# XPREV loaded first and taken up by quarters, X later, the small matrix products placed among XPREV's transposes, and layernorm statistics in a simpler form

## The edit

XPREV's first quarter is the first load of GpSimd's queue; identity, A and Bm follow, then the second quarter, `win`, the last two quarters, and `wg` at the end. X's four loads wait on SyncE's queue until XPREV's second quarter has landed. Each quarter of XPREV and X has a semaphore of its own, and VectorE takes each up as it lands. TensorE does one product after each bank of XPREV's transposes, and ScalarE's copies alternate likewise; ScalarE makes `rstd` of the next quarter ahead of the seventh bank of the present one. A tile's mean and variance come from one `bn_aggr` over both halves; before, it was one for each half, and eight small operations joined them. To keep the loads apart the tiles `a_t`, `bm_t` and `alt` keep their memory until XPREV is done.

The core of the diff (semaphores, memory and the later waits on the renamed semaphores are left out; `rstd(4, 0, 16)`, `moments(5, 0, 16)` and so on follow the new form):

```diff
-            e.wait_ge(s.ld_const, 96)
-            for k in range(2, L1 + 1):
-                product(k - 1, PS_mat, t.a_t, t.apow[k - 1])
-            for k in range(1, L1):
-                product(7 + k, PS_mat, t.bm_t, t.apow[k])
-            e.wait_ge(s.mat, 14)
-            for nt in range(2):
-                for m in range(2):
-                    mm = e.matmul(PS_alt[:, m, nt * 128:(nt + 1) * 128],
-                                  t.apow[L1][:, nt, m * 128:(m + 1) * 128],
+            def power(i):
+
+                if i == 0:
+                    e.wait_ge(s.ld_const, 64)
+                if i < 7:
+                    product(i + 1, PS_mat, t.a_t, t.apow[i + 1])
+                elif i < 14:
+                    product(i + 1, PS_mat, t.bm_t, t.apow[i - 6])
+                elif i == 14:
+                    e.wait_ge(s.mat, 14)
+                    for nt in range(2):
+                        for m in range(2):
+                            mm = e.matmul(PS_alt[:, m, nt * 128:(nt + 1) * 128],
+                                          t.apow[L1][:, nt, m * 128:(m + 1) * 128],
+                                          t.ident, start=True, stop=True)
+                    mm.then_inc(s.mm_mat, 1)
+                elif i < 30:
+                    product(i + 1, PS_mat, t.alt, t.alpow[i - 14])
+
+            def transpose_bank(src, tiles, n, hk):
+
+                if n >= 2:
+                    e.wait_ge(s.tr, n - 1)
+                ps = bank(n % 2)
+                for j in range(4):
+                    mm = e.matmul(ps[:, j * 128:(j + 1) * 128],
+                                  src[:, tiles + j, hk * 128:(hk + 1) * 128],
                                   t.ident, start=True, stop=True)
-            mm.then_inc(s.mm_mat, 1)
-            for k in range(2, L2 + 1):
-                product(14 + k, PS_mat, t.alt, t.alpow[k - 1])
+                mm.then_inc(s.mm_tr, 1)
 
             def transposes(src, tiles, n0):
-
                 for hk in range(8):
-                    n = n0 + hk
-                    if n >= 2:
-                        e.wait_ge(s.tr, n - 1)
-                    ps = bank(n % 2)
-                    for j in range(4):
-                        mm = e.matmul(ps[:, j * 128:(j + 1) * 128],
-                                      src[:, tiles + j, hk * 128:(hk + 1) * 128],
-                                      t.ident, start=True, stop=True)
-                    mm.then_inc(s.mm_tr, 1)
-
-            e.wait_ge(s.ld_wattn, 32)
+                    transpose_bank(src, tiles, n0 + hk, hk)
+
+            e.wait_ge(s.ld_ident, 16)
             for q in range(4):
                 e.wait_ge(s.xn, 4 * (q + 1))
-                transposes(t.xpq[q], 0, q * 8)
+                for hk in range(8):
+                    transpose_bank(t.xpq[q], 0, q * 8 + hk, hk)
+                    power(q * 8 + hk)
                 e.wait_ge(s.tr, 8 * (q + 1))
+                e.wait_ge(s.ld_win, 16)
                 for nt in range(2):
...
             mats = t.apow[2:] + t.gmat[1:] + [t.alt] + t.alpow[2:]
-            for j, dst in enumerate(mats):
-                e.wait_ge(s.mm_mat, j + 1)
-                copy(flat(dst), flat(PS_alt if dst is t.alt else PS_mat)).then_inc(s.mat, 1)
-
-            def rstd(run, n):
-                e.wait_ge(s.ln, 2 * run + 1)
-                e.activation(out=t.rstd[:, :n], in_=t.mv[:, :n, 1], func=AF.Ln,
+
+            def rstd(run, c, n):
+
+                e.wait_ge(s.ln, run + 1)
+                e.activation(out=t.rstd[:, c:c + n], in_=t.mv[:, c:c + n, 1], func=AF.Ln,
                              bias=t.eps, scale=1.0).then_inc(s.rstd, 1)
                 e.wait_ge(s.rstd, 2 * run + 1)
-                e.activation(out=t.rstd[:, :n], in_=t.rstd[:, :n], func=AF.Exp,
+                e.activation(out=t.rstd[:, c:c + n], in_=t.rstd[:, c:c + n], func=AF.Exp,
                              bias=0.0, scale=-0.5).then_inc(s.rstd, 1)
 
+            def transposed_bank(dst, n, hk, c0):
+                e.wait_ge(s.mm_tr, n + 1)
+                copy(dst[:, hk, c0:c0 + 512], bank(n % 2)).then_inc(s.tr, 1)
+
             def transposed(dst, n0, n):
-                for i in range(n0, n0 + n):
-                    e.wait_ge(s.mm_tr, i + 1)
-                    grp, hk = (i - n0) // 8, (i - n0) % 8
-                    copy(dst[:, hk, grp * 512:(grp + 1) * 512], bank(i % 2)).then_inc(s.tr, 1)
+                for i in range(n):
+                    transposed_bank(dst, n0 + i, i % 8, i // 8 * 512)
 
             e.wait_ge(s.eps, 1)
-            e.wait_ge(s.ld_small, 80)
+            rstd(0, 0, 4)
             for q in range(4):
-                rstd(q, 4)
                 if q:
                     e.wait_ge(s.mm_up, 2 * q)
-                transposed(t.xnpT[:, :, q * 512:(q + 1) * 512], q * 8, 8)
+                for hk in range(8):
+                    if hk == 6 and q < 3:
+                        rstd(q + 1, 4 * (q + 1), 4)
+                    transposed_bank(t.xnpT, q * 8 + hk, hk, q * 512)
+                    j = q * 8 + hk
+                    if j < 30:
+                        e.wait_ge(s.mm_mat, j + 1)
+                        dst = mats[j]
+                        copy(flat(dst), flat(PS_alt if dst is t.alt else PS_mat)).then_inc(s.mat, 1)
+                if q == 0:
+                    e.wait_ge(s.ld_small, 80)
                 for nt in range(2):
...
-            def stats(src, tt):
-                if own[0]:
-                    settle()
-                step(e.bn_stats(out=t.stats[:, 0, :], in_=src[:, tt, 0:512]))
-                step(e.bn_stats(out=t.stats[:, 1, :], in_=src[:, tt, 512:1024]))
+            def stats(src, tt, c, last=False):
+                half = t.stats[:, c % 2, :, :]
+                step(e.bn_stats(out=half[:, 0, :], in_=src[:, tt, 0:512]))
+                step(e.bn_stats(out=half[:, 1, :], in_=src[:, tt, 512:1024]))
                 settle()
-                step(e.bn_aggr(out=t.mv2[:, tt, 0, :], in_=t.stats[:, 0, :]))
-                step(e.bn_aggr(out=t.mv2[:, tt, 1, :], in_=t.stats[:, 1, :]))
-
-            def moments(run, n):
-                m0, v0 = t.mv2[:, 0:n, 0, 0], t.mv2[:, 0:n, 0, 1]
-                m1, v1 = t.mv2[:, 0:n, 1, 0], t.mv2[:, 0:n, 1, 1]
-                q0, q1 = t.tq0[:, 0:n], t.tq1[:, 0:n]
+                i = e.bn_aggr(out=t.mv[:, c, :], in_=half)
+                if last:
+                    i.then_inc(s.ln, 1)
+                else:
+                    step(i)
+
+            def moments(run, c, n):
+
                 settle()
-                step(e.tensor_tensor(out=q0, in0=m0, in1=m1, op=ALU.add))
+                e.wait_ge(s.ln, run + 1)
+                e.wait_ge(s.rstd, 2 * run + 2)
+                step(e.scalar_tensor_tensor(out=t.nmr[:, c:c + n], in0=t.mv[:, c:c + n, 0],
+                                            scalar=-1.0, in1=t.rstd[:, c:c + n], op0=ALU.mult,
+                                            op1=ALU.mult))
                 settle()
-                step(e.tensor_single_scalar(out=t.mv[:, 0:n, 0], in_=q0, scalar=0.5, op=ALU.mult))
-                settle()
-                step(e.tensor_tensor(out=q0, in0=m0, in1=m1, op=ALU.subtract))
-                settle()
-                step(e.tensor_single_scalar(out=q0, in_=q0, scalar=0.5, op=ALU.mult))
-                settle()
-                step(e.tensor_tensor(out=q0, in0=q0, in1=q0, op=ALU.mult))
-                settle()
-                step(e.tensor_tensor(out=q1, in0=v0, in1=v1, op=ALU.add))
-                settle()
-                step(e.tensor_single_scalar(out=q1, in_=q1, scalar=0.5, op=ALU.mult))
-                settle()
-                e.tensor_tensor(out=t.mv[:, 0:n, 1], in0=q1, in1=q0, op=ALU.add).then_inc(s.ln, 1)
-
-                e.wait_ge(s.rstd, 2 * run + 2)
-                e.wait_ge(s.ln, 2 * run + 1)
-                e.scalar_tensor_tensor(out=t.nmr[:, :n], in0=t.mv[:, :n, 0], scalar=-1.0,
-                                       in1=t.rstd[:, :n], op0=ALU.mult,
-                                       op1=ALU.mult).then_inc(s.ln, 1)
-                e.wait_ge(s.ln, 2 * run + 2)
-
-            def normalize(src, dst, n):
-                for tt in range(n):
-                    e.tensor_scalar(out=dst[:, tt, :], in0=src[:, tt, :],
-                                    scalar1=t.rstd[:, tt:tt + 1], scalar2=t.nmr[:, tt:tt + 1],
-                                    op0=ALU.mult, op1=ALU.add).then_inc(s.xn, 1)
-
-            e.wait_ge(s.ld_xp, 64)
+
+            def normalize(src, dst, tt, c):
+                e.tensor_scalar(out=dst[:, tt, :], in0=src[:, tt, :], scalar1=t.rstd[:, c:c + 1],
+                                scalar2=t.nmr[:, c:c + 1], op0=ALU.mult,
+                                op1=ALU.add).then_inc(s.xn, 1)
+
             for q in range(4):
+                e.wait_ge((s.ld_xp0, s.ld_xp1, s.ld_xp2, s.ld_xp3)[q], 16)
                 for tt in range(4):
-                    stats(t.xpq[q], tt)
```

(79 more changed lines are left out.)

## The program it belongs to

```python
x = x + attn(layernorm(x))            # x: (4, 4096, 1024) f32
x = x + ffn(layernorm(x))             # 32 experts, top 6, and a shared expert
def attn(x):
    u = x @ W_in + b_in               # 256 states
    gate = sigmoid(x @ W_gate + b_gate)
    h_t = h_(t-1) @ A + u_t @ Bm      # scan over 4096 steps
    y = (hs @ C.T + u @ D.T) * gate
    return y @ W_out + b_out
```

## Where the time went without the edit

| | |
|---|---|
| time, median of 3 | 1590.75 us (1583.86 to 1596.35) |
| profiled execution | 1592.9 us; span of its slowest core 1591.3 us |
| spans of the 8 cores | 1540.1 to 1591.3 us, granted clock 0.866 to 0.877 |
| TensorE, VectorE, ScalarE busy | 75%, 43%, 28% |
| DMA share and rate, 0 to 40 us | 1.00, 246 GB/s |
| DMA share and rate, 180 to 260 us | 1.02, 109 GB/s |
| DMA share, 260 to 300 us | 0.05 |
| granted clock, 40 to 80, 140 to 180, 180 to 200 us | 1.00, 0.59, 0.50 |
| VectorE's statistics of X | 148.52 to 177 us |

### One profiled run, no edit

The page is one execution under the profiler, slowest core; times in us unless marked ns, Lnnn a source line. Parts: engine busy times, 40 slices in busy tenths (PEclk is TensorE's granted clock), DMA queues, the critical chain, the costliest instruction groups (busy, mean ns, idle before and its releaser), DMA issues.

```text
span 1591.3 us, 23360 instructions; the slowest of 8 cores (1540.1 to 1591.3 us)
## 1 busy us (share of the span) xinstructions
PE 1186.6 (75%) x7109; PEld 634.8 (40%) x7109; DVE 678.8 (43%) x1302; ACT 444.2 (28%) x651; POOL 523.4 (33%) x542
## 2 busy tenths in 40 slices
PE   0456766999954248888888778878888852999986
PEld 0223334443432124444444434444444431566553
DVE  0056721816754893332233322322333311676665
ACT  0334331230351003343444433333443400111110
POOL 5000000100000314555555555555556403444431
PEclk9996578799966558999999999999999986999998
DMA  9999995399993406999999999999963399799984
GB/s 247 163 117 109 108 109 66 60 123 107 177 200 77 106 24 192 246 246 246 253 248 244 261 271 249 256 239 259 255 185 107 110 191 253 234 295 285 286 251 145
DMA packets 117599, 302.26 MB, mean 190 GB/s; under 512 B 40043, under 2 KB 42091, under 8 KB 108272
## 3 DMA queue, kind: packets, MB, share of 16 engines
q0 software_dynamic: 87344, 195.35, 64.5%
q1 hardware_dynamic: 30144, 105.42, 19.2%
HBM read 609.06 MB, written 121.63 MB: 459 GB/s over the span
## 4 chain that ended last, share of the span: by engine, by line
PE 40%; DMA 19%; DVE 12%; issue 11%; ACT 7%; another core or an unknown queue 7%; POOL 4%; DVEq 0%; ACTq 0%; POOLq 0%; SPq 0%
PE PS L581 12%; DMA xg<-XN,idx 11%; PE PS L648 4%; PE PS L463 3%; PE PS L493 3%; DVE y L1109 3%; PE PS L632 3%; DMA Y<-y 3%; DMA yg<-Y,posi 2%; DMA bm_t<-BM_T 2%; PE PS L314 2%; PE PS L341 2%; PE PS L356 2%; PE PS L556 1%
## 5 line engine op out<-in xcount | busy, mean ns | idle before, releaser
L581 PE MATMUL PS<-w,ht 128*128 x1024 | 261.7, 402 | 39.4 <-ACT ht L660 33.5
L1089 DVE COPY y<-PS 128x1024 f32<-128x1024 f32 x128 | 156.7, 1225 | 265.7 <-PE PS L581 197.6
L581 PE MATMUL PS<-w,xt 128*128 x1024 | 249.6, 388 | 1.1
L1213 POOL DMA_INDIRECT w<-WUB,widx x128 | 127.4, 995 | 318.3 <-issue 231.9
L660 ACT ACTIVATE xt<-PS 128x1024 bf16<-128x1024 bf16 x128 | 130.8, 1022 | 191.9 <-PE PS L556 137.8
L1230 POOL DMA_INDIRECT xg<-XN,idx x128 | 128.4, 1003 | 145.9 <-DVE idx L1060 48.3
L1272 POOL DMA_INDIRECT yg<-Y,posi x96 | 102.9, 1072 | 177.9 <-DVE y L1109 118.6
L581 PEld LDWEIGHTS PS<-w,ht 128*128 128x128 bf16 x1024 | 101.6, 102 | 144.3 <-issue 64.9
L1222 POOL DMA_INDIRECT w<-WDN,widx x128 | 127.2, 994 | 88.6 <-PE PS L581 53.2
L648 PE MATMUL PS<-w,s 128*128 128x512 bf16 x512 | 121.5, 396 | 32.5 <-DVE s L1120 31.9
L632 PE MATMUL PS<-xn2T,w 128*128 128x256 bf16 x1024 | 120.6, 281 | 33.3 <-DMA w<-WDN 33.3
(11 more groups left out here) (218 smaller groups left out, 1249.8 us busy)
## 6 DMA issues: line engine op xcount, KB each, us to landing
Y<-y SPq DMA_DIRECT2D x128, 512.0 KB
WUB<-WUP POOLq DMA_DIRECT2D x32, 1024.0 KB, 122.1
x<-X SPq DMA_DIRECT2D x4, 2048.0 KB, 22.2
X<-x SPq DMA_DIRECT2D x4, 2048.0 KB, 29.9
y<-X SPq DMA_DIRECT2D x16, 512.0 KB
OUT<-y SPq DMA_DIRECT2D x16, 512.0 KB
xpq<-XPREV POOLq DMA_DIRECT2D x4, 1024.0 KB, 64.4
XN<-xn SPq DMA_DIRECT2D x4, 1024.0 KB, 27.2
```

The costliest lines, as they stand in the source:

```text
L581: mm = e.matmul(out, lhsT, rhs, start=start, stop=stop)
L1089: e.tensor_copy(out=t.y[j % 3], in_=ps_d[j % 2]).then_inc(s.yev, 1)
L1213: e.indirect_dma_start(out=t.w[:, at:at + WROW // 2], out_offset=None, in_=WUB, in_offset=bass.IndirectOffsetOnAxis(ap=t.widx[:, j:j + 1], ...
```

## A guess before measuring

Load order, then dependent chains, bound the first 180 us. Transposes 76 us earlier, less 40 for products, leave 36; 9 from rstd and 2 from moments make 47: 1590.75 - 47 = 1544 us, range 1528 to 1564.

## On the chip

Faster: a run takes 4.6% less time than it did.

| | before | changed |
|---|---|---|
| time, median of 4 runs | 1593.52 us | 1518.62 us |
| ratio | | 0.954, 95% interval 0.949 to 0.9591 |
| profiled execution | 1592.9 us, span 1591.3 us (core 3) | 1520.03 us, span 1518.4 us (core 7) |
| spans of the 8 cores | 1540.1 to 1591.3 us | 1463.2 to 1518.4 us |

A forecast was written before the change was run, and what follows sets the result against it.

The forecast's parts named there:

- The start: XPREV's first transposes: first quarter's load 14 us, then perhaps 11 to the first transpose; near 25 us instead of 101, 76 earlier.
- the old wait: Before XPREV's transposes: products wait for `bm_t`, and XPREV's statistics for its load, until 86.48 us.
- The cost of the products: Among XPREV's transposes: the 30 products add some 1.15 us a step, 34 us or some 50 at low clock; 40 taken.
- The early rstd: In XPREV's quarters: `rstd` made inside the quarter before mostly removes the 3.7 us ahead of each quarter's transposes, 9 us.
- Nothing gives them back: Later stages: the 47 us gained stay; casts fill the queues until 260 us, but `wo` is needed only after the gate stage.
- the simpler statistics: Before x1 is normalized: simpler moments save 2 us more.
- X's statistics stay hidden: Around `pp`: X's statistics, 28 us, hide behind XPREV's last quarter and `pp`.
- The feared rival: XPREV's quarters: later ones land near 60 and 90 us, early wait holds, low clock; near 1592 us; slower given 0.02.

## Review

### Why the prediction was wrong

The forecast was 1544 us, in a range of 1528 to 1564; 1518.62 us was measured. The direction and the mechanism were right, two terms of the sum were mis-sized, and one claim about later stages was false.

**The main cause of the gain** is that XPREV is loaded first, together with the small products having gone from the wait ahead of XPREV's transposes to between them. The transposes start at 25.2 us instead of 104.6 (mean of the cores), 79.4 us earlier, and the four quarters with all 30 products in them take 64.0 us where they took 60.6 without; so the block reduction behind them (the matmuls of `pp`) starts some 76 us earlier, and the gate stage 75.9. Neither half does it alone. With the old order of the loads and everything else new, the reduction began at 141.8 us; with the new order and the products ahead of the quarters again, at 126.5; with both, at 89.1; before, at 165.2. What taking up XPREV by quarters adds to this was not measured by itself.

**The start was right.** It was put at 25 us from an estimated 14 us for the first quarter's load and 11 for statistics and normalization; the profiled core had 15.4 and 10.5. (The 86.48 us that the forecast gave as the end of the old wait is its length; it ended at 87.84.)

**The cost of the products was mis-sized: 40 us forecast, 16 measured.** With the products ahead of the quarters again, the quarters took 48.0 us instead of 64.0. The forecast added 1.15 us a step to each of 30 banks, and took a product's 1.01 us, in a stretch with a granted clock of 1.00, for full speed. It was the lower level: its four matmuls of 256 columns were some 0.2 us apart, 1.2 GHz. From the second quarter on the changed kernel's product took 0.60 us and a whole step 1.44. Two more things came back that the sum didn't have. The quarter's last product fills the time in which TensorE otherwise waited for ScalarE's last copies ahead of `win` (1.05 to 2.32 us in each quarter of the run with the products ahead). And `win`'s own 64 matmuls ran faster, with a median of 379 ns on every core, where in that run five of the eight had 586 to 631. What TensorE did before its clock rose: in the kernel before, the chain of products alone kept it busy for 9.49 of 19 us (41 to 60 us) and ran at the lower level throughout; in the first quarter of the changed kernel, with banks and products in turn, it was busy for 11.23 of 15 us, and the clock rose at 41.2 us, as the first `win` ran (at 34.1 to 43.0 us on the eight cores). The Trainium skill ("TensorE: Matmul & The Clock Gate", section "What's actually happening") puts it as "the default state is throttled, and activity releases the throttle"; these stretches agree.

**The early rstd was worth 15.1 us, not 9.** With ScalarE's rstd back at the start of its own quarter the quarters took 79.1 us. The gap of some 3.7 us ahead of a quarter was counted three times over; that the clock falls in a gap was not: the third quarter's products then ran at a granted clock of 0.51. Without products among the transposes the quarters went from 60.6 us before to 48.0 with the products ahead, 12.6 us less, for the early rstd and the simpler moments together. Some of that is `win` at the higher level: on the two cores where it stayed at 631 ns the quarters took 49.6 and 50.1 us.

**"Nothing gives them back" was false.** The forecast saw the 19 casts fill the queue and took the weights of y behind them to be early enough. Before, these loads were issued from 304 us on, when the casts had been done for some 40 us (DMA share 0.05 from 260 to 300 us), and landed in 14 to 19 us. Now the state stage ends some 76 us earlier (the profiled core issued them from 234 us on), while the casts are under way; `dtw` landed after 53.5 us and y waited 8.7 us in the mean, up to 14.4 us on one core and 27.7 on one of another execution. With 14 casts ahead instead of 19 the wait was gone, and the mean span fell by 10 us. Of the 76 us 68.6 were left at the routing, 2.3 of them won back between the output product and the routing, where the simpler statistics are all that was changed (2 forecast).

**The sum, corrected:** 79.4 - 16.0 + 12.6 = 76.0 us at the reduction, 75.9 at the gate stage; less 9.5 up to the output product (the wait, and a y stage 1.5 us longer after it), plus 2.3 from the statistics, 68.7; the mean span fell by 69.2. That X's statistics stay hidden was right: the way from the reduction to the gate stage took 135.5 us before and 135.7 changed. The timed difference of the slowest core, 74.9 us, is larger. The kernel before had a mean span of 1565.3 us in its first profiled execution, of 1549.6 in seven on another chip, while the changed kernel had 1482.3 (three executions) and 1480.4 (two) on the same two chips. What slowed that one execution of the kernel before behind the routing stays open.

**The feared rival** (XPREV's later quarters late beside X, ScalarE's early wait holding the present quarter back, products at the low clock) did not come, but for the low clock of the first quarter: all quarters landed within 46 us of their issue, and VectorE waited 1.02 us for the second, 0.40 for the third and not at all for the fourth.

### What to carry to other kernels

A chain of small dependent matmuls that fills a wait costs nothing there, until the wait goes; then try it between other matmuls rather than ahead of them, where they cover the latency of its copies. Here that cost 16 us, while ahead of them the chain kept the transposes waiting for 53 us more. Price matmuls from the spacing of their starts, at both levels, and look for short gaps that let the clock fall: three of some 4 us cost 15 us here. And when a stage moves earlier by tens of microseconds, check every load that is issued at its end: what was in front of it in the queue may no longer be done.

### What the runs showed of the hardware that was not expected

- The granted clock of a stretch can read 1.00 while the matmuls are spaced at 1.2 GHz. In both kernels that is so ahead of the trace's first record of the clock, at 113.2 us before and 41.2 changed on the profiled cores; the changed kernel's 25 to 40 us, and the kernel before at 41 to 60 us (length, busy us and instructions of PE, PEld, DVE, ACT, POOL, granted clock, DMA share, GB/s):

```profile
25.00:40.00 15.00, 11.23 (x64) 7.63 (x65) 8.35 (x19) 8.59 (x17) 0.00 (x0) 1.00 1.11 214
40.00:55.00 15.00, 10.05 (x80) 6.36 (x79) 6.76 (x17) 10.12 (x20) 0.00 (x0) 0.99 1.04 263
```

```profile
41.00:60.00 19.00, 9.49 (x38) 4.23 (x39) 0.00 (x0) 6.66 (x10) 1.24 (x2) 1.00 1.09 163
```

  The products took 1.01 us in both first stretches and 0.60 in the second. The spacing decides.
- A load of 512 KB behind memory-to-memory casts in the same queue took 18.9 us with the casts done, and 53.5 and, on one core, 75.1 us with casts still under way; cores that run the same program differ by 25 us in this one wait (2.6 to 27.7 in one execution).
